# First loads in two parts over two queues, and pads in three groups behind the rows of early expert tiles

## What was changed

The input of tile pair 0 and the embedding's weights are each loaded in two parts, features 0 to 255 and the rest: the input by the SyncE queue, the weights by the ScalarE queue. The first two products of tile 0 wait for the first parts alone, the third for the rest. Five products of zeros stand ahead instead of eleven. In the expert stage the rows of tile 6 are issued ahead of the wait for the pads' places, and the eight pads come in groups of two, three and three, with the rows of tiles 7 and 8 between them.

```diff
-        NX = 4
+        NX, KH0 = 4, 2
...
-                sp.dma_start(wtok[:, :, :], tok_wt[:, :, :]).then_inc(ld_tokw, 16)
-                load_x(0)
+                sp.dma_start(xin[0][:, 0:KH0, :], xt[0, :, 0:KH0, :]).then_inc(head_x, 16)
+                sp.dma_start(xin[0][:, KH0:KF, :], xt[0, :, KH0:KF, :]).then_inc(x_in[0], 16)
...
                 next_rows(5)
+                next_rows(6)
                 sp.wait_ge(tables, 2)
-                pad_rows(0, E // 2)
-                next_rows(6)
-                pad_rows(E // 2, E)
-                for t in range(7, NEARLY):
+                pad_rows(0, 2)
+                next_rows(7)
+                pad_rows(2, 5)
+                next_rows(8)
+                pad_rows(5, E)
+                for t in range(9, NEARLY):
                     next_rows(t)
...
+                act.dma_start(wtok[:, 0:KH0, :], tok_wt[:, 0:KH0, :]).then_inc(head_w, 16)
+                act.dma_start(wtok[:, KH0:KF, :], tok_wt[:, KH0:KF, :]).then_inc(ld_tokw, 16)
                 for s in range(2, NT):
...
-                    if j == 0:
+                    if t == 0:
+                        pe.wait_ge(head_x, 16)
+                        pe.wait_ge(head_w, 16)
+                    elif j == 0:
                         pe.wait_ge(x_in[n % NX], 16 * (n // NX + 1))
...
                     for k in range(KF):
+                        if t == 0 and k == KH0:
+                            pe.wait_ge(ld_tokw, 16)
+                            pe.wait_ge(x_in[0], 16)
...
-                for n in range(11):
+                for n in range(5):
 
                     mm(bank[3][0:TT, 0:D], zeros[:, 0:TT], zeros[:, :], start=True, stop=True)
-                pe.wait_ge(ld_tokw, 16)
                 for s in range(NT):
                     embed(s)
```

More of the change, by code:

```diff
@@ L258, in vit_tower_kernel @@
             whi_done, wlo_done, wbias = semb("whi_done"), semb("wlo_done"), semb("wbias")
-            x_in = [semb(f"x_in{n}") for n in range(NX)]
+            head_x, head_w, x_in = semb("head_x"), semb("head_w"), [semb(f"x_in{n}") for n in range(NX)]
             mva_done, rsa_done, mvb_done, rsb_done = semb("mva_done"), semb("rsa_done"), semb("mvb_done"), semb("rsb_done")
```

## The program it belongs to

```python
h = einsum('blf,hf->blh', patches(x), W) + b            # 64 images, 36 patches of 768
h = concatenate([cls_tok, h], axis=1)                   # 37 tokens an image, 192 wide
h = h + attention(layernorm(h))                         # 12 heads of 64, causal mask
xn = layernorm(h)
probs, idx = top_k(softmax(xn @ gate_w + gate_b), 2)    # 8 experts, 2 for each token
probs = probs / sum(probs)
hid = gelu(einsum('nc,ech->neh', xn, w1) + b1)
out = h + sum(probs * take(einsum('neh,ehc->nec', hid, w2) + b2, idx))
```

## The kernel as it stood

| what | value |
|---|---|
| time, median of 3 runs | 559.33 us (557.51 to 560.38) |
| the profiled execution's own time | 560.96 us |
| span of its profile | 559.2 us |
| TensorE matmul (PE) busy | 535.7 us, 96% |
| VectorE (DVE) busy | 374.5 us, 67% |
| ScalarE (ACT) busy | 244.5 us, 44% |
| GpSimd (POOL) busy | 181.4 us, 32% |
| chain that ended last: share of PE | 74% |

### Profiler output for the unedited kernel

The page is one execution under the profiler, slowest core; times in us unless marked ns, Lnnn a source line. Parts: engine busy times, 40 slices in busy tenths (PEclk is TensorE's granted clock), DMA queues, the critical chain, the costliest instruction groups (busy, mean ns, idle before and its releaser), DMA issues.

```text
span 559.2 us, 13353 instructions
## 1 busy us (share of the span) xinstructions
PE 535.7 (96%) x4367; PEld 515.3 (92%) x4368; DVE 374.5 (67%) x1115; ACT 244.5 (44%) x555; POOL 181.4 (32%) x211
## 2 busy tenths in 40 slices
PE   9999999999999999999999999599999999999991
PEld 9989989999999999999999888499999999999991
DVE  3896788678888878778797975365455554555440
ACT  1453355646556554555455563123333333333330
POOL 6332100141414325141423426632333333333332
PEclk9999999999999999999999999989999999999997
DMA  8882047010101011250107412522233322333321
GB/s 323 199 281 78 1 88 150 8 33 12 33 7 34 15 25 33 79 191 8 32 12 244 173 27 52 97 39 42 41 45 45 47 43 42 42 43 44 44 31 15
DMA packets 26511, 39.18 MB, mean 70 GB/s; under 512 B 7740, under 2 KB 23130, under 8 KB 25690
## 3 DMA queue, kind: packets, MB, share of 16 engines
q1 hardware_dynamic: 14206, 25.72, 15.9%
q0 software_dynamic: 11968, 8.09, 10.8%
q10 hardware_dynamic: 288, 4.72, 2.3%
HBM read 27.55 MB, written 10.88 MB: 69 GB/s over the span
## 4 chain that ended last, share of the span: by engine, by line
PE 74%; DVE 13%; issue 4%; POOL 3%; ACT 2%; DMA 2%; SPq 1%; POOLq 0%; DVEq 0%
PE bank L1368 14%; PE bank L1195 9%; PE bank L1171 7%; PE bank L1289 5%; PE bank L1353 4%; PE bank L1211 4%; PE bank L1274 3%; PE bank L1230 3%; PE bank L1262 3%; PE bank L1343 3%; PE bank L1345 3%; PE bank L1344 3%; PE bank L1346 3%; PE bank L1347 3%; DVE rinv L839 2%
## 5 line engine op out<-in xcount | busy, mean ns | idle before, releaser
L498 POOL DMA_INDIRECT out<-yout,idx x44 | 68.1, 1547 | 128.9 <-ACT yout L640 99.4
L1368 PE MATMUL bank<-w2s,hidt 128*128 x528 | 94.6, 330 | 1.3 <-ACT hidt L635 0.8
L1368 PEld LDWEIGHTS bank<-w2s,hidt 128*128 128x128 f32 x528 | 88.5, 192 | 2.1 <-issue 1.8
L450 POOL DMA_INDIRECT queue<-xr,sli x44 | 63.1, 1434 | 65.7 <-issue 63.4
L1195 PE MATMUL bank<-xpar,wpq 128*128 128x222 f32 (+1 forms) x660 | 83.0, 279 | 0.4 <-issue 0.2
L1195 PEld LDWEIGHTS bank<-xpar,wpq 128*128 128x128 f32 (+1 forms) x660 | 76.7, 192 | 1.9 <-ACT qk L579 0.5
L1015 DVE TENSOR_TENSOR ysum<-bank,b2s 128x192 f32<-128x192 f32 x44 | 15.7, 358 | 80.2 <-PE bank L1368 80.0
L630 ACT ACTIVATE hid<-bank 128x384 f32<-128x384 f32 x88 | 38.4, 488 | 70.0 <-PE bank L1347 70.0
L579 ACT COPY qk<-bank 128x444 f32<-128x444 f32 x66 | 34.9, 529 | 49.4 <-PE bank L1195 49.1
L640 ACT ACTIVATE yout<-ysum,xq 128x192 f32<-128x192 f32 x44 | 20.1, 456 | 78.3 <-DVE ysum L1015 78.3
L1289 PE MATMUL bank<-wo,zt 128*111 128x192 f32 x264 | 46.6, 327 | 0.8 <-ACT zt L599 0.8
(11 more groups left out here) (203 smaller groups left out, 1037.6 us busy)
## 6 DMA issues: line engine op xcount, KB each, us to landing
wb<-in_xt SPq DMA_DIRECT2D x11, 666.0 KB, 7.5
xq<-queue SPq DMA_DIRECT2D x44, 97.0 KB, 1.9
w1bs<-in_w SPq DMA_DIRECT2D x2, 1536.0 KB, 15.0
w1as<-in_w SPq DMA_DIRECT2D x1, 3072.0 KB, 10.7
w2s<-in_w ACTq DMA_DIRECT2D x1, 2880.0 KB, 12.0
out<-h SPq DMA_DIRECT2D x21, 83.2 KB
w2s<-in_w ACTq DMA_DIRECT2D x1, 1728.0 KB, 6.5
wb<-in_w_qkv SPq DMA_DIRECT2D x1, 1152.0 KB, 10.1
```

What stands on the lines that cost most here:

```text
L450: nc.gpsimd.indirect_dma_start(out=queue[:, :], out_offset=bass.IndirectOffsetOnAxis(sli[p][0:rows, c:c + 1], 0), in_=xr[p][0:rows, j, k, ...
L498: nc.gpsimd.indirect_dma_start(out=acc[:, :], out_offset=bass.IndirectOffsetOnAxis(idx[u][:, :], 0), in_=yout[u][:, :], in_offset=None, bo ...
L1368: last = mm(bank[y_bank(t)][:, 0:D], hidt[:, k, :], w2_f[:, bass.ds(e * (KH * D) + k * D, D)], start=(k == 0), stop=(k == KH - 1))
```

## Measured

The kernel now needs 1.1% less time.

The kernel after takes 553.15 us (median of 8 runs, 551.96 to 555.71) where the kernel before, run beside it, took 559.56 us: a ratio of 0.989, with a 95% interval of 0.9859 to 0.992. The kernel is faster, by 1.1%. The profiled execution took 553.32 us, with a span of 551.5 us.

The account below looks back on a forecast made before the run. The prediction took TensorE to pace the kernel where the change acts, its longest wait being for an expert tile's rows. Its sum was 559.3 - 8.5 + 0.5 - 0.7, about 550.5 us, range 548.5 to 554.5.

Parts of the forecast that it names:

- the main term: Expert stage, TensorE's wait for tile 6's rows: 5.21 us standing still plus 3.32 us of slow restart, 8.5 us saved.
- The low clock behind the wait: Tile 6 to tile 7 after the stall: granted clock 0.57, 7.92 us where the tile after takes 4.60 us, costing 3.32 us.
- The waits of tiles 7 and 8: Expert stage: their rows, now behind two and three pads, should just fit; 0.5 us of waits allowed.
- The start: Kernel start: five products of zeros instead of eleven and split first loads gain at most 1.5 us, counted as 0.7 us.
- The strongest way to the other side: Embedding at half clock (6 us in 40 tiles), tiles 7 and 8 each waiting: ending near 563 us; slower given 0.04.

## Looking back

### Why the prediction was right, and which term was too large

The prediction forecast a gain of 8.8 us, to 550.5 us with a range of 548.5 to 554.5: 8.5 us from a wait, 0.7 us from the start, less 0.5 us of new waits. Measured were 6.4 us by the medians, to 553.15 us. Direction and mechanism held, and the main term was too large.

**The main cause: the rows of tile 6 no longer stand behind four pad writes.** The prediction said that TensorE stands still until these rows land and then runs at a low clock, and that issuing them ahead of the pads takes both away. With the new order of rows and pads alone the kernel took 554.49 us against 559.79 us (ratio 0.992, 0.9889 to 0.9951), and with tile 6's rows moved ahead but the pads left in two groups of four 554.00 us (ratio 0.9905, 0.9873 to 0.9938). Both are most of the whole change's ratio of 0.989. In the trace of the changed kernel the rows go out at 351.54 us instead of 358.05 us, and land 2.0 us after that instead of 3.8 us; they could not go much earlier, since their buffer, tile 2's, is free only at 350.8 us. Tile 5's turn (the transposes of its rows on TensorE) to tile 7's takes 11.47 us, where three profiles of the kernel before show 19.16, 18.96 and 16.51 us. The first of the three counts from this line:

```profile
350.70 0.33 PE L1326 MATMUL bank<-ident,xq 128*128 128x128 f32 x1
```

The rows were also moved ahead of the wait for the pads' places, and no run moved them ahead of the pads alone. That wait ended by 353.15 us in the kernel before; rows issued then and landing 2.0 us after that would still be there before TensorE wants them, at 356.6 us. By this estimate the cost lay in the pads.

**The low clock behind the wait: right.** In the first profile of the kernel before the granted clock is 0.57 in the 7.5 us behind the wait, and 0.50, the 1.2 GHz level, in the first 4 us of them. With twenty idle products put into the wait, the rows still landed at 362 us and the pads were written as before, but the granted clock stayed at 1.00 and tile 6 to 7 took 5.27 us instead of 7.92. The low clock thus cost about 2.6 us on top of a wait of 5.2 us in that profile; a wait of 3.5 us left 6.78 us, so about 1.5 us. The Trainium skill (TensorE: Matmul & The Clock Gate, section "HAM oscillation — how this bites in real kernels") describes this: a wait for a DMA puts the array back to the half rate, and the products after it start cold. These traces agree, with 0.57 against 1.00.

**The term that was too large: what the wait costs, 8.5 us, from one execution and a wrong base.** First, the prediction compared the slow tile with a later tile of 4.60 us, and so put the slow products at 3.32 us. Without the wait tile 6 to tile 7 takes 5.30 us, of which 0.38 us is a gap for which the trace names no releaser, just behind a load of the tile's expert number by TensorE's own queue (0.30 us from 356.7 us), and tile 5 to 6 takes 6.17 us. So the first profile itself bears 19.16 - 11.47 = 7.7 us. Second, that execution (560.96 us) was dear: the mean of the three profiles is 18.21 us, which leaves 6.7 us. This is 1.8 us less than forecast.

**The waits of tiles 7 and 8: nearly right.** Forecast were 0.5 us. From tile 7 to tile 12 the changed kernel takes 24.33 us against 23.69, 23.46 and 23.43 us before, so 0.8 us more, of which 0.40 us is the wait for tile 8's rows. In the two runs with only the order of issues changed it takes 24.77 us (pads in three groups) and 24.93 us (in two). That three groups show no gain over two fits the trace: the buffers for tiles 7 and 8 come free only at 356.98 and 362.43 us, when tiles 3 and 4 have been scaled, and the rows go out 0.9 us later. By then the pads ahead of them have been issued, so the buffers and not the pads set when these rows are issued. With two groups of four the pads are out only 0.4 and 0.8 us after the buffers are free.

**The start: seen, and gone before it counts.** Forecast were 0.7 us. The first token transpose comes at 12.21 us instead of 12.77 to 13.39 us in three profiles of the kernel before. But at about 96 us TensorE shows a gap of 0.60 us with no releaser named, which none of the six profiles with the old start has there; with the start changed alone it is 0.32 us, at the same instruction. A further 0.26 us of this kind is new at the turn of tile 4. At tile 5's turn the changed kernel stands at 350.46 us, the three of before at 350.70, 349.99 and 350.48 us: nothing is left. The start alone measured 559.23 us, ratio 0.9994 (0.9972 to 1.0016), no gain that can be told from none. What makes the gaps is not known. Two parts over two queues bring the first data as a whole no sooner: their last part lands at 6.9 us in both kernels, and only the first parts are there at 4.5 us. From 2.5 to 5 us the DMA engines move 366 GB/s before and 365 GB/s after. The Trainium skill (DMA: Bandwidth & Descriptors, section "Issuing engines are not separate DMA queues") says that transfers issued by different engines share the same 16 DMA engines; the trace agrees, in that the second queue adds no bandwidth there.

**The strongest way to the other side did not come.** The prediction feared that fewer zeros would hold the embedding at the half clock, and that tiles 7 and 8 would each wait as tile 6 did. Behind a wait of 0.75 us the 32 instructions of the embedding ran 0.17 us apart, the pace of before; tile 7's rows cost no wait and tile 8's 0.40 us.

Summed over the three terms: 1.8 us less from the wait, 0.3 us more of later waits and 0.7 us less from the start make 2.8 us, against 553.15 - 550.5 = 2.65 us by the medians. That these agree so closely is partly luck. The span of the changed kernel's profile is 7.3 us shorter than the mean of the three before, not 6.4 us, and 1.5 us of that lies behind tile 12's turn, where the order of issues is the same: from there to the end it takes 165.24 us, and 165.65, 167.59 and 166.88 us before. Why this stretch varies by 1.9 us between executions of one kernel is not known. It is also open why the rows of tile 6, issued at nearly the same time behind the same four pads, landed after 2.6 us in one execution and after 4.2 us in another.

### What to carry to other kernels

A load that the busiest engine waits for should not stand behind writes that nobody needs yet in the same queue: moving one issue ahead of four others was worth 5 to 6 us here, and dividing the rest more finely nothing, since the buffers came free at about the time when the pads were out anyway. A long wait of TensorE costs more than its length, where the products behind it run at the lower clock: 1.5 to 2.6 us more behind waits of 3.5 and 5.2 us here. But read the cost against the same stretch without the wait, not against a later one, and from more than one execution. A gain at the start counts only if it is still there at the point that sets the end.

### What the runs showed of the hardware

- The same wait changes much between executions of one program: 5.21, 5.54 and 3.54 us in three profiles of the kernel before, with 7.92, 7.36 and 6.78 us for the tile behind it. The stretch at the low clock is not a fixed price for each wait: the longest of the three waits is not the one with the dearest tile.
- Behind the short waits for rows, 0.40 us in the changed kernel and 0.97 us with the idle products put in, the granted clock stayed at 1.00.
- At the very start the record of the granted clock does not show the slow pace. In these stretches of the kernel after (busy time and instructions of PE, weight loads, VectorE, ScalarE and GpSimd; then granted clock, DMA share and GB/s) it is 1.00 throughout, while the instructions of the products of zeros start 0.35 us apart (3.54 us for ten) and those of the embedding from 6.92 us on 0.17 us apart. What sets the slow pace is not shown:

```profile
1.20:3.80 2.60, 2.57 (x8) 2.49 (x9) 0.24 (x1) 1.28 (x1) 2.54 (x6) 1.00 0.71 201
...
6.90:9.00 2.10, 2.08 (x13) 2.08 (x14) 1.41 (x7) 0.00 (x0) 1.38 (x8) 1.00 1.02 377
```
